# Mamba scan: chain begun two steps ahead, log1p off VectorE, three products on VectorE

**Trace summary.** The page is one execution under the profiler, slowest core; times in us unless marked ns, Lnnn a source line. Parts: engine busy times, 40 slices in busy tenths (PEclk is TensorE's granted clock), DMA queues, the critical chain, the costliest instruction groups (busy, mean ns, idle before and its releaser), DMA issues. The chain is left out here.

```text
span 5171.4 us, 63769 instructions
## 1 busy us (share of the span) xinstructions
PE 4372.9 (85%) x18792; PEld 2767.3 (54%) x18792; DVE 3756.1 (73%) x4656; ACT 3034.9 (59%) x6956; POOL 2993.0 (58%) x2190
## 2 busy tenths in 40 slices
PE   6777777777777777777777799999999899999998
PEld 3444444444444444455444465666666456666663
DVE  5889898888888889888888564555556345555563
ACT  5656665666665566666666455666655356666553
POOL 4878777777887878788888233434433024443330
PEclk8888888888888888888888899999999999999999
DMA  4333333333333333333333000000000000000000
GB/s 154 118 112 119 123 123 126 113 123 123 122 123 123 108 123 123 118 123 126 126 123 123 17 0 15 1 1 1 0 7 0 17 15 0 0 0 0 7 0 17
DMA packets 88461, 360.91 MB, mean 70 GB/s; under 512 B 11424, under 2 KB 18496, under 8 KB 88224
## 3 DMA queue, kind: packets, MB, share of 16 engines
q1 hardware_dynamic: 88224, 358.23, 19.4%
HBM read 353.47 MB, written 4.72 MB: 69 GB/s over the span
## 5 line engine op out<-in xcount | busy, mean ns | idle before, releaser
L243 PE MATMUL banks<-st,ident 128*128 128x320 f32 (+1 forms) x4096 | 1315.4, 457 | 457.3 <-POOL st L547 353.8
L539 POOL TENSOR_TENSOR dbu<-dtx,Bb 128x640 f32<-128x640 f32 x1024 | 1547.5, 1545 | 0.1
L382 ACT ACTIVATE banks<-dt,aneg 128x320 f32<-128x320 f32 x2048 | 994.9, 521 | 872.4 <-DVE st L467 720.9
L459 DVE TENSOR_TENSOR_SCAN banks<-banks,dbu 128x641 f32<-128x641 f32 x768 | 1145.7, 1492 | 221.6 <-ACT banks L382 186.5
L243 PEld LDWEIGHTS banks<-st,ident 128*128 128x128 f32 x4096 | 811.9, 206 | 893.6 <-POOL st L547 444.2
L1242 POOL TENSOR_TENSOR pb_s<-pb_s,rc_s 128x512 f32<-128x512 f32 x512 | 521.4, 1039 | 794.8 <-DVE rc_s L1199 794.8
L1193 DVE TENSOR_REDUCE nmx_s<-banks 128x2 f32<-128x512 f32 x512 | 330.0, 686 | 537.6 <-PE banks L1021 537.6
L547 POOL TENSOR_TENSOR st<-st,Cb 128x640 f32<-128x640 f32 (+1 forms) x256 | 402.4, 1572 | 506.9 <-DVE st L459 506.9
L467 DVE TENSOR_TENSOR st<-banks,Cb 128x640 f32<-128x640 f32 (+1 forms) x768 | 609.1, 793 | 88.3 <-PE banks L243 0.9
L1136 ACT ACTIVATE pb_s<-banks,nmx_s 128x256 f32<-128x256 f32 x1024 | 470.9, 472 | 251.1 <-DVE nmx_s L1193 250.8
L205 PE MATMUL banks<-hn,wconv 128*128 128x320 f32 x1024 | 436.5, 588 | 118.1 <-DVE hn L436 118.1
(11 more groups left out here) (144 smaller groups left out, 6337.0 us busy)
## 6 DMA issues: line engine op xcount, KB each, us to landing
Bb<-scratch SPq DMA_DIRECT2D x256, 640.0 KB, 4.0
Cb<-scratch SPq DMA_DIRECT2D x256, 640.0 KB, 3.9
scratch<-bcf SPq DMA_DIRECT2D x64, 40.0 KB, 1.5
hT<-in_xT SPq DMA_DIRECT2D x1, 2048.0 KB, 9.1
cwb<-in_cw SPq DMA_DIRECT2D x8, 256.0 KB
out_xT<-hT SPq DMA_DIRECT2D x8, 256.0 KB, 2.1
wi<-in_wi SPq DMA_DIRECT2D x4, 256.0 KB
weights<-in_L_qT SPq DMA_DIRECT2D x1, 512.0 KB, 3.7
```

Of the source, the lines that this page charges most:

```text
L243: mm = pe.matmul(PY[:, h, used(n):TOK], ident[:], STH[i % RING][:, h, used(n):TOK], start=False, stop=(i == NS - 1))
L382: e = a(DAH[i % 2][:, h, :TOK], dt[n % 2][:, h, :], ACT.Exp, scale=aneg[layer(n) % 2][:, h, i:i + 1])
L459: v.tensor_tensor_scan(h, x, dbu[i % RING][:, :UNIT + TOK], 0.0, ALU.mult, ALU.add).then_inc(s["scan"], 1)
L539: gp.tensor_tensor(DBUH[i % RING][:, :, :TOK], dtx[n % 2][:], bcast(Bb[i // CHUNK][:, i % CHUNK, :], 1, HALF), ALU.mult).then_inc(s["dbu"], 1)
```

**Starting point.**

- profiled execution: 5173.23 us, span 5171.4 us
- busy, whole span: PE 85%, DVE 73%, ACT 59%, POOL 58%
- scan stage: about 0 to 2850 us
- 1000 to 1400 us: busy: PE 311.06, DVE 358.26, ACT 245.00, POOL 318.96 us; granted clock 0.88
- one step (a row of log1p to the same row of the next): 1201.42 to 1245.54 us
- first operation of log1p (L444), one a step: mean 867 ns
- product with C on VectorE (L467), 12 a step: mean 826 ns
- product with C on GpSimd (L547), 4 a step: mean 1640 ns
- idle of VectorE before scans (L459), 1000 to 1400 us: 28.1 us, 24.8 of it for ACT

**Task.**

```python
xz = einsum('bsd,ed->bse', rmsnorm(x), ip_w)
xi, z = split(xz, 2)
xi = silu(causal_conv(xi, taps=4) + cb)
dt, Bm, Cm = split(einsum('bse,fe->bsf', xi, xp_w), [8, 24])
dt = softplus(dt @ dtp_w.T + dtp_b)
dA  = exp(dt[..., None] * -exp(A_log))
dBu = dt[..., None] * Bm[:, :, None, :] * xi[..., None]
h_t = dA_t * h_(t-1) + dBu_t            # 16 states, 320 tokens
y = sum_s h[..., s] * C[..., s] + xi * Dp
out = x + (y * silu(z)) @ op_w.T
```

**Modification.** Steps of the chain for batch n+2 that ran in step n+1 (silu, B and C, dt, exp, squares) run in step n. The polynomial's constant additions go to ScalarE (`lead`), its products to GpSimd. The norm's factor stays in PSUM, `mx` and `u` have two buffers. GpSimd keeps one of its four products with C (state 9). On VectorE the pieces between states stand between a scan and its product instead of behind the product. The core of the diff:

```diff
-    BY_POOL = (1, 5, 9, 13)
+    BY_POOL = (9,)
...
             def before(n):
 
+                more, far = n + 1 < STEPS, n + 2 < STEPS
                 return {
                     0: lambda: dx_mm(n),
-                    2: lambda: (bc_mm(n + 1), dt_mm(n + 1, 0)) if n + 1 < STEPS else None,
-                    3: lambda: dt_mm(n + 1, 1) if n + 1 < STEPS else None,
-                    4: lambda: z_mm(n + 1, 0) if n + 1 < STEPS else None,
-                    5: lambda: z_mm(n + 1, 1) if n + 1 < STEPS else None,
-                    6: lambda: out_mm(n - 1) if n else None,
-                    7: lambda: ms(n + 2) if n + 2 < STEPS else None,
-                    10: lambda: xi_mm(n + 2, 0) if n + 2 < STEPS else None,
-                    12: lambda: xi_mm(n + 2, 1) if n + 2 < STEPS else None,
+                    1: lambda: z_mm(n + 1, 0) if more else None,
+                    2: lambda: z_mm(n + 1, 1) if more else None,
+                    3: lambda: ms(n + 2) if far else None,
+                    4: lambda: out_mm(n - 1) if n else None,
+                    7: lambda: xi_mm(n + 2, 0) if far else None,
+                    8: lambda: xi_mm(n + 2, 1) if far else None,
+                    10: lambda: (bc_mm(n + 2), dt_mm(n + 2, 0)) if far else None,
+                    11: lambda: dt_mm(n + 2, 1) if far else None,
...
-            ms(0)
-            for h in range(HALF):
-                xi_mm(0, h)
-            bc_mm(0)
-            for h in range(HALF):
-                dt_mm(0, h)
-            for h in range(HALF):
-                z_mm(0, h)
-            ms(1)
-            for h in range(HALF):
-                xi_mm(1, h)
+            for n in range(2):
+                ms(n)
+                for h in range(HALF):
+                    xi_mm(n, h)
+                bc_mm(n)
+                for h in range(HALF):
+                    dt_mm(n, h)
+                if n == 0:
+                    for h in range(HALF):
+                        z_mm(n, h)
...
-                after(act, s["hn"], n)
-                a(rstd[:], lnv[:], ACT.Exp, scale=-0.5).then_inc(s["rstd"], 1)
+                a(F[0][:, :TOK], lnv[:], ACT.Exp, scale=-0.5).then_inc(s["rstd"], 1)
...
             def squares(n, which):
                 act.wait_ge(s["u"], n + 1)
+                after(act, s["ratio"], n * (NQ - 1))
                 for i in which:
-                    a(sqr[i][:], u[:], ACT.Square, bias=shifts[:, i:i + 1]).then_inc(s["sqr"], 1)
+                    a(sqr[i][:], u[n % 2][:], ACT.Square, bias=shifts[:, i:i + 1]).then_inc(s["sqr"], 1)
+
+            def lead(n):
+                act.wait_ge(s["sqr"], n * NQ + NQ)
+                for i in range(NQ):
+                    a(sqr[i][:], sqr[i][:], ACT.Identity, bias=shifts[:, NQ + i:NQ + i + 1],
+                      scale=LOG1P_LEAD if i == 0 else 1.0).then_inc(s["lead"], 1)
...
-                    0: lambda: silus(n + 1 if more else None, n),
-                    2: lambda: (bc_ev(n + 1), spread(n + 1, 0)) if more else None,
-                    3: lambda: spread(n + 1, 1) if more else None,
-                    4: lambda: (decay_of_dt(n + 1), square(n + 2) if far else None) if more else None,
-                    5: lambda: copy_z(n + 1) if more else None,
-                    6: lambda: squares(n + 1, (0, 1)) if more else None,
-                    7: lambda: squares(n + 1, (2, 3)) if more else None,
-                    8: lambda: norm(n + 2) if far else None,
+                    0: lambda: square(n + 2) if far else None,
+                    1: lambda: copy_z(n + 1, 0) if more else None,
+                    2: lambda: copy_z(n + 1, 1) if more else None,
+                    3: lambda: norm(n + 2) if far else None,
+                    8: lambda: silus(n + 2 if far else None, n + 1) if more else None,
+                    10: lambda: (bc_ev(n + 2), spread(n + 2, 0)) if far else None,
+                    11: lambda: spread(n + 2, 1) if far else None,
+                    12: lambda: decay_of_dt(n + 2) if far else None,
+                    13: lambda: squares(n + 2, (0, 1)) if far else None,
+                    14: lambda: squares(n + 2, (2, 3)) if far else None,
+                    15: lambda: lead(n + 2) if far else None,
...
-            square(0)
-            norm(0)
-            silus(0, None)
-            bc_ev(0)
-            spread(0, 0)
-            spread(0, 1)
-            decay_of_dt(0)
-            copy_z(0)
-            squares(0, range(NQ))
-            square(1)
-            norm(1)
+            for n in range(2):
+                square(n)
+                norm(n)
+                silus(n, n - 1 if n else None)
+                bc_ev(n)
+                spread(n, 0)
+                spread(n, 1)
+                decay_of_dt(n)
+                squares(n, range(NQ))
+                lead(n)
+                if n == 0:
+                    copy_z(n, 0)
+                    copy_z(n, 1)
...
-            def log1p(n, which):
-                dve.wait_ge(s["sqr"], n * NQ + NQ)
-                for i in which:
-                    if i == 0:
-                        after(dve, s["lp"], n)
-                        v.tensor_scalar(ratio[:], sqr[0][:], LOG1P[0][1], LOG1P_LEAD, ALU.add,
-                                        ALU.mult).then_inc(s["ratio"], 1)
-                    else:
-                        dve.wait_ge(s["ratio"], n * NQ + i)
-                        v.scalar_tensor_tensor(ratio[:], sqr[i][:], LOG1P[i][1], ratio[:], ALU.add,
-                                               ALU.mult).then_inc(s["ratio"], 1)
...
-            def behind(n):
-
-                more, far = n + 1 < STEPS, n + 2 < STEPS
+            def amid(n):
+
+                far = n + 2 < STEPS
                 return {
                     0: lambda: gate(n - 1) if n else None,
-                    8: lambda: log1p(n + 1, (0, 1)) if more else None,
-                    9: lambda: log1p(n + 1, (2, 3)) if more else None,
-                    10: lambda: (normed(n + 2) if far else None, residual(n - 1) if n else None),
+                    6: lambda: normed(n + 2) if far else None,
+                    7: lambda: residual(n - 1) if n else None,
...
                     scan(n, i)
+                    if i in todo:
+                        todo[i]()
                     if i not in BY_POOL:
                         cmul(n, i)
-                    if i in todo:
-                        todo[i]()
...
+            def log1p(n, i):
+                if i == 1:
+                    gp.wait_ge(s["lead"], n * NQ + NQ)
+                    after(gp, s["lp"], n)
+                after(gp, s["ratio"], n * (NQ - 1) + i - 1)
+                gp.tensor_tensor(ratio[:], (ratio if i > 1 else sqr[0])[:], sqr[i][:], ALU.mult).then_inc(s["ratio"], 1)
+
+            def softplus(n, part):
+                if part == 0:
+                    gp.wait_ge(s["ratio"], (n + 1) * (NQ - 1))
+                    gp.tensor_tensor(lp[:], u[n % 2][:], ratio[:], ALU.mult).then_inc(s["lp"], 1)
+                elif part == 1:
+                    after(gp, s["dA"], (n - 1) * NS)
+                    gp.wait_ge(s["lp"], n + 1)
+                    gp.tensor_tensor(dt[n % 2][:], lp[:], mx[n % 2][:], ALU.add).then_inc(s["dt"], 1)
+                else:
+                    after(gp, s["dbu"], (n - 1) * NS)
+                    gp.wait_ge(s["dt"], n + 1)
+                    gp.tensor_tensor(dtx[n % 2][:], dt[n % 2][:], xi[n % 2][:], ALU.mult).then_inc(s["dtx"], 1)
...
+                    if 4 <= i < 7 and n + 1 < STEPS:
+                        log1p(n + 1, i - 3)
+                    if 11 <= i < 14 and n + 1 < STEPS:
+                        softplus(n + 1, i - 11)
```

More of the change, by code:

```diff
@@ L79, in mamba @@
     lnv = sb("lnv", [P, TOK], F32)
-    rstd = sb("rstd", [P, TOK], F32)
     hn = sb("hn", [P, TAPS - 1 + TOK], F32)
@@ L84, in mamba @@
     ab = sb("ab", [P, HALF, TOK], F32)
-    mx = sb("mx", [P, HALF, TOK], F32)
-    u = sb("u", [P, HALF, TOK], F32)
+    mx = [sb(f"mx{q}", [P, HALF, TOK], F32) for q in range(2)]
+    u = [sb(f"u{q}", [P, HALF, TOK], F32) for q in range(2)]
     sqr = [sb(f"sqr{i}", [P, HALF, TOK], F32) for i in range(NQ)]
     ratio = sb("ratio", [P, HALF, TOK], F32)
-    shifts = sb("shifts", [P, NQ], F32)
+    shifts = sb("shifts", [P, 2 * NQ], F32)
     lp = sb("lp", [P, HALF, TOK], F32)
@@ L110, in mamba @@
         "zeros", "shifts", "wts", "wconv", "aexp", "aneg", "diag", "wdt_mm", "wdt", "sq", "ms_mm", "lnv", "rstd", "hn",
-        "xi_mm", "silu", "bc_mm", "bcf", "bcw", "dt_mm", "spread", "u", "sqr", "ratio", "lp", "dt", "dtx",
+        "xi_mm", "silu", "bc_mm", "bcf", "bcw", "dt_mm", "spread", "u", "sqr", "lead", "ratio", "lp", "dt", "dtx",
         "z_mm", "zraw", "sz", "dA", "dbu", "scan", "cmul", "pmul", "dx_mm", "y_mm", "yz", "out_mm", "res")}
@@ L199, in xi_mm @@
                     pe.wait_ge(s["wconv"], layer(n) + 1)
-                    if n >= 2 and new_layer(n - 2):
```

(78 more changed lines are left out.)

**After the run.** The edit saved 1.7% of the run time.

The changed kernel took 5086.11 us (median of 4 runs, 5082.74 to 5088.34) beside 5171.2 us for the kernel before (median of 4): ratio 0.9833, 95% interval 0.9816 to 0.9850, 85 us faster. The forecast was 5140 us, 31 us faster.

What follows compares the result with a forecast made beforehand. VectorE was taken to set the scan stage's pace, with ScalarE having to bring decays in rhythm. About -0.7 us a step over 62 steps gave -45 us; 5171 - 45 + 15 for the start made about 5140 us, range 5085 to 5225.

Steps and rivals of the forecast that it cites:

- -2.0 us of work: Scan stage, VectorE, per step: log1p's four operations leave (4.5 us), three products come (2.5 us), 2.0 us less.
- -0.4 of hidden latency: Scan stage, per step: norm, residual and gate between a scan and its product hide perhaps 0.4 us of its latency.
- +1.8 of waits: Scan stage, per step: the scan's waits, mostly for ScalarE, grow from 3.1 to about 4.9 us.
- a small unknown: Scan stage, per step: an unnamed remainder added to -2.0 - 0.4 + 1.8, giving say -0.7 us.
- the sum of VectorE's work: Scan stage, per step: only log1p's 4.5 us off and three products' 2.5 us on were counted, 2.0 us less.
- a 4.2 us wait before the scan of state 10: Silus behind state 9's decay, ScalarE waiting about 2 us for the convolution; the scan waits about 4.2 us.
- The 0.7 us expected at the decay of state 1: Scan stage: ScalarE's four more passes at 0.82 us lie before this decay; some 0.7 us of wait there.
- The slower side: Convolution at TensorE's lower clock, silus waiting over 2 us longer every step, kernel near 5250 us; chance of slower 0.33.
- Two batches prepared ahead: Kernel start: two batches are prepared before the first decay, an estimated 15 us net more.

**Why the forecast had the direction right and less than half of the gain.**

**The main cause.** VectorE's own work sets most of a step in the scan stage, and the change took work off it: the four operations of log1p (4.5 us a step) for three products with C (2.5 us), and 0.9 us of the norm, which had been held up by GpSimd. Scans and gate now wait 2.0 us longer and operations start 0.5 us closer together, so a step went from 44.11 to 42.67 us. With log1p alone put back on VectorE the changed kernel took 5420 us instead of 5086: an ordinary step grew to 47.78 us. Neither half of the swap would do alone: that run had the three products on VectorE and lost, and with them put back on GpSimd, which had taken over log1p's products, the kernel took 5259 us. No run has the new order of the chain with both halves undone, so what beginning the chain two steps ahead brings by itself isn't shown.

**The step's ledger.** The forecast said -2.0 us of work, -0.4 of hidden latency, +1.8 of waits and a small unknown, -0.7 us a step. The traces show -1.44, from 44.11 to 42.67 us:

| term, us a step | forecast | measured |
|---|---|---|
| log1p off VectorE | -4.5 | -4.5 (3 x 1.22 + 0.87) |
| three products on VectorE | +2.5 | +2.5 (3 x 0.82) |
| the norm | not priced | -0.9 (1.41 to 0.52) |
| scans waiting | +1.8 | +1.4 (1.73 + 1.00 + 0.26 before; 4.02, and 0.67 in every second step, after) |
| gate waiting for TensorE | not priced | +0.6 (1.19 in every second step) |
| the rest: starts closer together | -0.4 | -0.5 (what is left of 1.44) |

**The step that failed** is the sum of VectorE's work: the norm was left out of it, at nothing and without a reason. All waits together grew by 2.0 us where 1.8 was forecast and the closer starts gave 0.5 for 0.4, but the work fell by 2.9 us and not by 2.0, and the 0.9 is the norm. It had stood in the profile as 1.41 us for 320 columns, while log1p's operation of the same kind took 0.82 us for 640 where GpSimd was idle. From the timeline of the kernel before:

```profile
1201.42 2.87 DVE L448 SCALAR_TENSOR_TENSOR ratio<-sqr,ratio 128x640 f32<-128x640 f32 x2
...
1201.65 1.96 POOL L547 TENSOR_TENSOR st<-st,Cb 128x640 f32<-128x640 f32 x1 [2.76 <-DVE st L459]
...
1206.07 1.53 POOL L524 TENSOR_TENSOR dt<-lp,mx 128x640 f32<-128x640 f32 x1
1206.54 1.41 DVE L436 SCALAR_TENSOR_TENSOR hn<-hT,vec,rstd 128x320 f32<-128x320 f32 x1
...
1243.39 0.82 DVE L448 SCALAR_TENSOR_TENSOR ratio<-sqr,ratio 128x640 f32<-128x640 f32 x1
```

These operations of VectorE read two tensors from SBUF. Begun while a GpSimd instruction ran, they were held until it was done. The norm (1206.54 to 1207.95) ended 0.35 us after GpSimd's instruction (1207.60), and so did all 62 norms of the kernel before that began beside one; the second log1p operation of the pair ended at 1204.29, 0.68 us after GpSimd's (1203.61), as did all 66 such. With the norm moved behind the product and its factor in SBUF in the changed kernel, it again ended 0.35 us after GpSimd's instruction, and took 1.12 us. The change did two things to it, and either is enough: with the factor back in SBUF the changed kernel took 5085 us and the norm 0.53, since it now begins 0.17 us ahead of GpSimd; with the factor in PSUM the kernel before brought the norm to 0.54 us beside the same GpSimd instructions.

The Trainium skill, "SBUF — State Buffer", section "SBUF: two separate sides", describes this as an exclusive lock: a VectorE operation with two SBUF inputs and a GpSimd operation that reads SBUF share one pair of ports, and whichever starts first keeps the pair for its whole instruction. The traces agree on who is held: the norm took 1.12 us behind GpSimd's product, and GpSimd's product 1.76 us instead of 1.55 behind the norm. That is 0.21 us more where the norm had 0.36 us left to run, so not all of the overlap was lost.

**What the norm was worth** isn't its 0.9 us times 64. In the kernel before, with its factor in PSUM alone, it was 0.87 us shorter, but a step fell by 0.13 us only (44.11 to 43.98): the scan of state 12 stood 1.00 us instead of 0.26 for GpSimd's products with B, which come behind its softplus. From the first gate to the last that was 15 us (24 for the whole kernel), where 0.87 us a step would have been 56. The new order spreads softplus over three states, and no scan of the changed kernel waits for GpSimd between 1000 and 1400 us. There, with norm, residual and gate put behind the product of their state, a norm 0.58 us longer (its factor in SBUF) cost 19 us (5060 to 5079), half of the full 37. So the ledger shows where VectorE's time went, and doesn't say that the kernel would be slower by each term. Of the 54 us that the forecast lacked, the runs give the norm 15 us in the old order and, by an estimate (19 x 0.87 / 0.58), 29 in the new; the rest isn't taken apart by a run, but for the three steps below that prepare a layer.

**The silus.** The forecast of a 4.2 us wait before the scan of state 10, while ScalarE does the silus between two table loads, was right: 4.02 us, with ScalarE waiting 1.45 for the second half of the convolution where about 2 were forecast. Two waits came otherwise. The 0.7 us expected at the decay of state 1, behind ScalarE's four new passes, doesn't appear. In every second step the gate stood 1.19 us for TensorE and the scan of state 3 0.67 us for ScalarE, seen in this stretch of the changed kernel's timeline:

```profile
1189.05 1.34 PE L242 MATMUL banks<-st,ident 128*128 128x320 f32 x4 [0.99 <-DVE st L465]
1191.39 2.50 PE L242 MATMUL banks<-st,ident 128*128 128x320 f32 x4 [0.99 <-DVE st L465]
...
1193.93 0.82 DVE L473 TENSOR_TENSOR yz<-banks,sz 128x640 f32<-128x640 f32 x1 [1.19 <-PE banks L242]
...
1200.82 1.50 DVE L457 TENSOR_TENSOR_SCAN banks<-banks,dbu 128x641 f32<-128x641 f32 x1 [0.67 <-ACT banks L386]
```

The same four passes take 1.34 us and then 2.50: TensorE fell to its lower level (1.2 instead of 2.4 GHz) just before the gate, with a mean grant of 0.76 between 1186 and 1196 us. In the steps between, at full speed, the gate waited 0.03 us.

**The order between scan and product.** The forecast counted norm, residual and gate between a scan and its product as a gain of 0.4 us. The closer starts are there (scan to scan with the norm in between 2.57 us, and 2.79 with the norm behind the product), but the product comes later, and with it the decay after next and TensorE's sum. With the three pieces behind the product again the changed kernel took 5060 us, 26 us less: the silus' wait fell to 3.35 us and the gate's from 6.1 to 0.2 us in 400. This part of the change works against the rest.

**The slower side didn't come.** The forecast's way to a slower kernel was a convolution at the lower clock. Between the norm and the silus it ran in 2.32 us a half, with a granted clock of 1.00 from 1206 to 1226 us. Before, TensorE stood 3.44 us for GpSimd's product of state 9 just ahead of the convolution. In the changed kernel that product is still GpSimd's, but the convolution lies ahead of it, and TensorE stands 0.16 us. The row of the kernel before, and that of the changed one:

```profile
1203.66 2.50 PE L243 MATMUL banks<-st,ident 128*128 128x320 f32 x4 [3.44 <-POOL st L547]
...
1218.54 1.34 PE L242 MATMUL banks<-st,ident 128*128 128x320 f32 x4 [0.16 <-POOL st L554]
```

The granted clock between 1000 and 1400 us is 0.96 instead of 0.88; which of the moves raised it isn't shown.

**The start and the ends.** Two batches prepared ahead put the first gate back by 12.5 us (15 forecast). Three steps that prepare a layer took 49.33 to 49.38 us before and 43.15, 45.22 and 45.89 after: together about 9.5 us more of a gain than three ordinary steps give. Neither the forecast nor a run here explains that part; it differs between the runs (48.10 and 43.01 us for two such steps with the pieces behind).

**What to carry to other kernels.**

Where an operation's mean is more than its size explains, compare it with the same kind at another place: here 1.41 us for 320 columns beside 0.82 for 640 said that it was held by a neighbour, and a change that moves it or one of its inputs changes its price. Work taken off the engine that sets the pace is worth its busy time less the waits that open; find them by following the other engines' long stretches in the new order. Pieces put ahead of an instruction that others wait for hide latency and hand on delay; try both places.

**What was not expected of the hardware.**

- A norm of 0.53 us took 1.12 us (changed kernel, pieces behind, factor in SBUF) or 1.41 us (kernel before) when begun during a GpSimd instruction, and ended 0.35 us after it in both. With one input in PSUM it took 0.54 us beside the same instruction.
- log1p's operation takes 0.80 to 0.83 us when it begins ahead of GpSimd's instruction or alone, and ends 0.68 us after that instruction when it begins inside it, mostly 2.03 us long. Two of three did so when log1p was put back in the new order (mean 1.61 us), one of three in the kernel before (1.22 us).
- TensorE's lower clock came, in every second step between 1000 and 1600 us of the changed kernel, behind three states in which it took their passes every 2.34 us with gaps of 1.0 us; why only there stays open.
